# A language-model tower on one core: shared passes in attention and experts, and inverse roots spread by DMA

### What is the reference?

```python
h = tok(x, ...)                       # below; x: 8 x 512 tokens
h = h + attn(_layernorm(h), ...)      # linear attention: 4 heads of 32, 4 memory slots
h = h + ffn(_layernorm(h), ...)       # 8 experts, 64 -> 128 -> 64, the top two of them weighted
# tok: D = 128, four layers of 128 -> 512 -> 128
x = emb[tokens]
x = x + _fast_memory(x, mask, ...)    # a scan over the sequence
x = _ln(x, norm_g, norm_b)
for i in range(4):
    h = _ln(x, ln_g[i], ln_b[i])
    h = gelu(h @ W1[i] + b1[i]) @ W2[i] + b2[i]
    x = x + h
h = x @ head_W + head_b               # 64 columns
# attn: out = rmsnorm(softmax(q) @ context(softmax(k), v) @ w_out + b_out, g_out) + x
```

### What was edited?

In the layers the inverse roots of units 3 to 31 are stored to DRAM and read back into every partition of an SBUF tile, which the product reads in place of the PSUM bank. Turning and statistics run three units ahead instead of two. In attention three passes that normalize the output become one form with a per-partition scalar, in four pieces, with the gain folded into a second, wider copy of the projection; centring and scaling become one pass in four pieces. In the experts GpSimd takes six of eight low parts. The loops of attention and experts are written out, and the extra semaphore increments of `alone` are gone.

```diff
 # SyncE (new)
+            for j in range(SPREAD_BY_PE, L * B):
+                slot = j % 4
+                sp.wait_ge(rstd_ready, B + j + 1)
+                sp.dma_start(roots_hbm[slot].rearrange("(p t) -> p t", t=NT), rstd[:, slot, :]).then_inc(rstd_stored, 16)
+                sp.wait_ge(rstd_stored, (j - SPREAD_BY_PE + 1) * 16)
+                sp.wait_ge(normed, B + j - 3 + FREE)
+                sp.dma_start(rstd_row[:, slot, :], roots_hbm[slot].partition_broadcast(P)).then_inc(rstd_loaded, 16)
 # VectorE, layers
             def norm_x(j):
-                dve.wait_ge(rstd_bc, j + (B + 1))
-                dve.tensor_tensor(xn[:, j % 2, :], x[:, j % B, :], bank[BB], ALU.mult).then_inc(normed, 1)
+                if j < SPREAD_BY_PE:
...
+                else:
+                    dve.wait_ge(rstd_loaded, (j - SPREAD_BY_PE + 1) * 16)
+                    by_tile = rstd_row[:, j % 4, :].rearrange("p (q t) -> p t q", t=NT)
+                    dve.tensor_tensor(tiles(xn[:, j % 2, :], P), tiles(x[:, j % B, :], P), by_tile,
+                                      ALU.mult).then_inc(normed, 1)
...
-                if j + 2 < L * B:
-                    row_stats((j + 2) % 4, j + (B + 3))
+                if j + 3 < L * B:
+                    row_stats((j + 3) % 4, j + (B + 4))
 # TensorE, layers
             for j in range(L * B):
-                if j + 2 < L * B:
-                    turn(x[:, (j + 2) % B, :], x_ready, j + 3, j + (B + 2))
-                if j + 1 < L * B:
+                if j + 3 < L * B:
+                    turn(x[:, (j + 3) % B, :], x_ready, j + 4, j + (B + 3))
+                if j + 1 < SPREAD_BY_PE:
                     broadcast((j + 1) % 4, j + (B + 1))
 # attention
-                    last = mm(bank[4 * k + 1][:, 2 * P + t * D2:2 * P + (t + 1) * D2], qT[:, k, t * P:(t + 1) * P],
-                              mx_sb[:, k, :])
+                    last = mm(o_view(k)[:, :, t, :], qT[:, k, t * P:(t + 1) * P],
+                              mx_sb[:, k, :].rearrange("p (w c) -> p w c", w=2))
...
-                act.activation(at(h1, b), bank[4 * k + 1][:, 2 * P:4 * P], ACT.Copy).then_inc(o_ready, 1)
+                act.activation(o_sb[:, k, :, :].rearrange("p w n -> p (w n)"), bank[4 * k + 1],
+                               ACT.Copy).then_inc(o_ready, 1)
...
-            def z_of(b, k, v):
-
-                own.wait(v)
-                dve.tensor_tensor(tiles(zf[:, k, :]), tiles(t_sb[:, k, :]), per_tile(at(s0, b), D2),
-                                  ALU.mult).then_inc(z_ready, 1)
+            def z_of(b, k):
+
+                for t in range(NT):
+                    tile = slice(t * D2, (t + 1) * D2)
+                    last = dve.tensor_scalar(zf[:, k, tile], h0[:, b, :][:, tile], mv0[:, b, :, 0][:, t:t + 1],
+                                             s0[:, b, :][:, t:t + 1], ALU.subtract, ALU.mult)
+                last.then_inc(z_ready, 1)
...
             def scaled_output(b, k):
 
                 dve.wait_ge(r2_ready, b + 1)
-                own.inc(dve.tensor_tensor(tiles(t_sb[:, k, :]), tiles(at(h1, b)), per_tile(r2[:, k, :], D2), ALU.mult))
-
-            def gained_output(b, k, v):
-                own.wait(v)
-                own.inc(dve.tensor_tensor(tiles(t_sb[:, k, :]), tiles(t_sb[:, k, :]), row64(R_GOUT), ALU.mult))
-
-            def add_base(b, k, v):
                 dve.wait_ge(res_ready, b + 1)
-                own.wait(v)
-                dve.tensor_tensor(at(h1, b), t_sb[:, k, :], at(h0, b), ALU.add).then_inc(h1_ready, 1)
...
+                for t in range(NT):
+                    tile = slice(t * D2, (t + 1) * D2)
+                    last = dve.scalar_tensor_tensor(h1[:, b, :][:, tile], o_sb[:, k, 1, tile], r2[:, k, t:t + 1],
+                                                    h0[:, b, :][:, tile], ALU.mult, ALU.add)
+                last.then_inc(h1_ready, 1)
 # experts
+LO_BY_DVE = (0, 4)
+LO_BY_POOL = tuple(e for e in range(E) if e not in LO_BY_DVE)
...
+            def hidden_lo(n):
+
+                slot = n % NSLOT
+                pool.wait_ge(hwhi_act, n + 1)
+                pool.tensor_tensor(hw_lo(slot), hw[:, slot, :], hw_hi[:, slot * S:(slot + 1) * S].bitcast(fp32),
+                                   ALU.subtract).then_inc(hwlo_pool, 1)
+
+            for n in range(UNITS):
+                if n % E in LO_BY_POOL:
+                    hidden_lo(n)
...
-            with dve.Fori(0, B // 2 - 1) as g:
-                dve_experts(g, True)
-            dve_experts(B // 2 - 1, False)
+            for n in range(UNITS + 6):
+                if n < UNITS:
+                    dve_job(n)
+                if 1 <= n <= UNITS and (n - 1) % E in LO_BY_DVE:
+                    hidden_lo(n - 1)
+                if n % E == SKEW + 2 and n >= E:
+                    output(n // E - 1)
```

More of the change, by code:

```diff
@@ L43 @@
 FREE = 1
-TURN_OWN = 20 + 4 * NT
 SKEW = 3
 AHEAD = 5
+SPREAD_BY_PE = 3
 HALF = B // 2
@@ L71, with units_before @@
 NCON = 466
+LO_BY_DVE = (0, 4)
+LO_BY_POOL = tuple(e for e in range(E) if e not in LO_BY_DVE)
+UNITS = B * E
+def units_before(n, of):
+    return n // E * len(of) + sum(e < n % E for e in of)
 class Own:
     def __init__(self, engine, semaphore):
-        self.engine, self.semaphore, self.base, self.n = engine, semaphore, 0, 0
+        self.engine, self.semaphore, self.n = engine, semaphore, 0
     def inc(self, instruction):
@@ L82, in inc @@
         self.n += 1
-        return self.base + self.n
+        return self.n
     def wait(self, value):
         self.engine.wait_ge(self.semaphore, value)
[L88 to L95, removed]
 def build(nc, tok_in, emb_in, wupd_in, wf_in, w1_in, w2_in, headw_in, cols_in, rows_in, cons_in,
@@ L194, in build @@
         KEXP = S + NMEM
+        roots_hbm = nc.dram_tensor("roots", (4, P * NT), fp32).ap()
         weights_space = w_all[:, :, :, :, :, :].rearrange("p l w f h n -> p (l w f h n)")
@@ L352, in _ @@
             load("wqkv", wqkv_raw[:, :], wqkv_in)
-            load("wout", wout[:, :], wout_in)
+            load("wout", wout[:, 0:D2], wout_in)
             load("memv", memv[:, :], memv_in)
@@ L358, in _ @@
             load("eb2", eb2_raw[:, :], eb2_in)
[L360 to L365, removed]
+            for j in range(SPREAD_BY_PE, L * B):
[5 more added lines that the diff above has]
+                sp.dma_start(rstd_row[:, slot, :], roots_hbm[slot].partition_broadcast(P)).then_inc(rstd_loaded, 16)
+            for b in range(B):
+                sp.wait_ge(out_ready, b + 1 + FREE)
+                dst = out_hbm[b, :, :].rearrange("(t p) c -> p t c", p=P)
+                sp.dma_start(dst, tiles(h1[:, b, :])).then_inc(stored[b % 2], 16)
             sp.wait_ge(stored[0], 16 * (B // 2))
@@ L441, in residual_base @@
             def residual_base(b, k):
[L443 removed]
+                v = own.inc(pool.tensor_tensor(r0_in[:, k, 0:NT], mv0[:, b, :, 1], eps_row[:, 0:NT], ALU.add))
                 own.wait(v)
                 own.inc(pool.tensor_tensor(r0_in[:, k, NT:2 * NT], r0_in[:, k, 0:NT], mhalf[:, 0:NT], ALU.pow))
[L446 removed]
+                v = own.inc(pool.tensor_tensor(tiles(xc[:, k, :]), tiles(h0[:, b, :]), per_tile(mv0[:, b, :, 0], D2),
                                                ALU.subtract))
@@ L451, in residual_base @@
                 pool.wait_ge(z_ready, b + 1)
-                alone(pool, "pool")
                 own.wait(v)
-                alone(pool, "pool")
-                pool.tensor_tensor(at(h0, b), at(h0, b), xc[:, k, :], ALU.add).then_inc(res_ready, 1)
+                pool.tensor_tensor(h0[:, b, :], h0[:, b, :], xc[:, k, :], ALU.add).then_inc(res_ready, 1)
             def output_norm(b, k):
@@ L489, in _ @@
             pool.memset(w_pad[:, :, 4 * E:P], 0.0).then_inc(pad_zeroed, 1)
-            with pool.Fori(0, B // 2 - 1) as g:
-                own.enter(g, 2 * 8)
+            for g in range(B // 2 - 1):
                 pool_turn(g, True)
-                own.leave(B // 2 - 1)
             pool_turn(B // 2 - 1, False)
+            def hidden_lo(n):
[6 more added lines that the diff above has]
+                    hidden_lo(n)
         @block.scalar
@@ L652, in _ @@
             act_turn(0, True, False)
-            with act.Fori(1, B // 2 - 1) as g:
+            for g in range(1, B // 2 - 1):
                 act_turn(g, True, True)
@@ L697, in copy_gates, with copy_sum, gelu, hidden_hi @@
                                ACT.Copy).then_inc(gates_copied, 1)
[L700 to L727, removed]
+            def copy_sum(b):
+                act.wait_ge(y_done, b + 1)
+                act.activation(y_sb[:, b % 2, :], bank[6 + b % 2], ACT.Copy).then_inc(y_copied, 1)
+            def gelu(n):
+                act.wait_ge(e1_done, n + 1)
+                act.activation(hg[:, n % NSLOT, :], bank[n % 4], ACT.Gelu,
+                               bias=eb1_fold[:, n % E:n % E + 1]).then_inc(eg_done, 1)
+            def hidden_hi(n):
+                slot = n % NSLOT
```

(159 more changed lines are left out.)

126 lines of the change are left out of this document (31 added, 95 removed).

### What does the profiler show before the change?

The page is one execution under the profiler, slowest core; times in us unless marked ns, Lnnn a source line. Parts: engine busy times, 40 slices in busy tenths (PEclk is TensorE's granted clock), DMA queues, the critical chain, the costliest instruction groups (busy, mean ns, idle before and its releaser), DMA issues.

```text
span 508.5 us, 7061 instructions
## 1 busy us (share of the span) xinstructions
PE 439.5 (86%) x2081; PEld 361.9 (71%) x2081; DVE 381.7 (75%) x931; ACT 323.7 (64%) x530; POOL 156.3 (31%) x368
## 2 busy tenths in 40 slices
PE   3857579999999999999999959686868499999996
PEld 2754368888888888888889948575756367878774
DVE  4965665888888888888875974877775778989894
ACT  1135375888888888888894143443337388989893
POOL 0236543233333333333301772637273200000000
PEclk9986797999999999999997566665668589999999
DMA  6500000000000000000000000000000000000000
GB/s 240 218 1 0 1 1 1 1 1 1 0 1 0 2 1 2 0 1 0 1 0 2 1 1 1 1 0 1 0 0 1 1 1 11 10 10 10 10 12 21
DMA packets 7477, 7.22 MB, mean 14 GB/s; under 512 B 5140, under 2 KB 5912, under 8 KB 7192
## 3 DMA queue, kind: packets, MB, share of 16 engines
q1 hardware_dynamic: 7448, 6.87, 4.1%
HBM read 5.82 MB, written 1.05 MB: 14 GB/s over the span
## 4 chain that ended last, share of the span: by engine, by line
PE 71%; DVE 12%; ACT 9%; issue 5%; POOL 2%; DMA 0%; DVEq 0%; SPq 0%; ACTq 0%; POOLq 0%
PE ps L1246 60%; PE ps L1267 3%; PE ps L1275 3%; ACT w_all L712 2%; PE ps L1403 2%; PE ps L1440 1%; ACT hid L706 1%; PE ps L1553 1%; DVE stats L797 1%; DVE x L821 1%; DVE st L1028 1%; DVE st L934 1%; DVE qmax L977 1%; ACT x L595 1%; DVE hid L1216 1%
## 5 line engine op out<-in xcount | busy, mean ns | idle before, releaser
L867 DVE TENSOR_TENSOR hid_lo<-hid,hid_hi 128x1024 fp32r<-128x1024 f32 x64 | 78.4, 1225 | 46.6 <-ACT hid_hi L562 46.6
L557 ACT ACTIVATE hid<-ps,b_fold 128x512 f32<-128x512 f32 x128 | 83.8, 682 | 37.2 <-PE ps L1246 37.2
L1246 PE MATMUL ps<-xn_hi,w_all 128*128 128x512 f32 x256 | 90.2, 414 | 0.0
L1246 PE MATMUL ps<-hid_hi,w_all 128*128 128x512 f32 x256 | 84.2, 390 | 0.0
L562 ACT ACTIVATE hid_hi<-hid 128x1024 fp32r<-128x1024 f32 x64 | 67.8, 1060 | 2.0
L1246 PEld LDWEIGHTS ps<-xn_hi,w_all 128*128 128x128 f32 x256 | 50.0, 195 | 10.0
L1246 PEld LDWEIGHTS ps<-hid_hi,w_all 128*128 128x128 f32 x256 | 48.2, 188 | 10.4 <-DVE hid_lo L867 0.4
L1246 PE MATMUL ps<-xn_lo,w_all 128*128 128x512 f32 x128 | 51.3, 401 | 0.0
L706 ACT ACTIVATE hid<-ps,eb_fold 128x512 f32<-128x512 f32 x64 | 43.9, 689 | 10.2 <-PE ps L1246 10.2
L1246 PE MATMUL ps<-hid_lo,w_all 128*128 128x512 f32 x128 | 49.8, 389 | 0.0
L1216 DVE TENSOR_TENSOR hid<-hid,ps 128x512 f32<-128x512 f32 x64 | 43.6, 682 | 6.4 <-ACT hid L706 6.3
(11 more groups left out here) (221 smaller groups left out, 905.1 us busy)
## 6 DMA issues: line engine op xcount, KB each, us to landing
hh<-in_tokens SPq DMA_DIRECT2D x8, 256.0 KB, 8.0
hid<-in_w SPq DMA_DIRECT2D x2, 1024.0 KB, 8.9
out<-hh SPq DMA_DIRECT2D x8, 128.0 KB, 2.0
ew_raw<-in_expert_w SPq DMA_DIRECT2D x1, 512.0 KB, 10.1
ew_raw<-in_expert_w SPq DMA_DIRECT2D x1, 256.0 KB, 10.3
cons<-in_constants SPq DMA_DIRECT2D x1, 233.0 KB, 2.6
wqkv_raw<-in_w_qkv SPq DMA_DIRECT2D x1, 192.0 KB, 10.6
rows<-in_rows SPq DMA_DIRECT2D x1, 100.5 KB, 3.0
```

Source lines behind the costliest of these rows:

```text
L557: act.activation(hid[:, j % 2, f, :], bank[f], ACT.Gelu, bias=b1_fold[:, j // B * F + f:j // B * F + f + 1]).then_inc(gelu_done, 1)
L867: dve.tensor_tensor(hid_lo[:, j % 2, 2 * p:2 * p + 2, :], hid[:, j % 2, 2 * p:2 * p + 2, :], hid_hi[:, j % 2, 2 * p:2 * p + 2, :].bitcast( ...
L1246: return pe.matmul(out, lhsT, rhs, start=start, stop=stop)
```

### How fast was the old version?

| | before |
|---|---|
| time, median of 3 | 505.76 us (505.65 to 506.64) |
| profiled execution: its time, its span | 510.27 us, 508.5 us |
| busy over the span: PE, DVE, ACT, POOL | 439.5, 381.7, 323.7, 156.3 us |
| layers, 145 to 205 us: PE, DVE, ACT busy of 60 us | 60.0, 48.5, 49.4 us, clock 1.00 |
| attention, 345 to 375 us: PE, DVE, ACT busy of 30 us | 21.1, 23.4, 12.3 us, clock 0.61 |
| experts, 420 to 508 us: PE, DVE, ACT busy of 88 us | 79.4, 75.4, 72.3 us, clock 1.00 |
| GpSimd's chain from statistics to root, one row | about 2.6 us |
| sum_q to sum_q of the next turn, from 346.88 to 372.51 us | 25.6 us |

### What was predicted before the run?

The prediction took TensorE to bound the layers, VectorE the end of attention's turns, and VectorE, ScalarE and TensorE nearly level in the experts. Sum: 505.8 - 10.4 - 3.4 - 1 = 491 us, range 481 to 502.

### What happened to the run time?

Change in run time: -3.5%.

| | before | after |
|---|---|---|
| time, median | 506.20 us (505.65 to 507.66) | 488.38 us (486.69 to 490.28) |
| ratio, 95% interval | | 0.9645 (0.9597 to 0.9693) |
| profiled execution: span | 508.5 us | 488.5 us |
| layers end (last residual) | 271.5 us | 256.4 us |
| from there to the first sum_q | 26.7 us | 27.0 us |

The stages are cut at starts of instructions in the two timelines. Of 20.0 us between the spans, the layers gave 15.1 and the turns of attention 6.6; what lies between and after took back 1.7, 0.4 of it in the experts. The profiled execution of the kernel before took 510.27 us, more than any of the four timed ones, so the spans lie further apart than the medians (17.8 us).

A forecast was written before the change was run, and what follows sets the result against it.

The forecast's parts named there:

- The broadcasts off TensorE: Layers: taking four broadcasts of 0.36 us per unit off TensorE in 29 of 32 units saves 10.4 us.
- the round trip: Layers: roots' store and load through DRAM, 2.0 and 3.0 us, plus GpSimd's chain, 2.6, hidden within nearly two units, 12 us.
- The rival: Layers: DRAM round trip in series on one queue takes 7 us a unit, adding 19 us, about 521 us; slower: chance 0.08.
- Attention: Attention's turns: 0.6 us for each of four turns and 1 us for loops written out, 3.4 us gained.
- shorter passes: End of an attention turn on VectorE: eight short passes take about 1.2 us instead of 2.5; 0.6 us a turn counted.
- the loops: Attention: writing out the loops gains 1 us.
- Experts: cancellation: Experts: VectorE's relief and GpSimd's 1.26 us subtraction in the chain to the second product cancel, 0 to 2 us gained.
- The feared slowing of VectorE: Experts: GpSimd slows VectorE while both work, 0.75 instead of 0.42 us.

### Why was the prediction right about the time, and where its parts were not?

The forecast was 491 us, 481 to 502, from 505.8. Measured were 488.4 us and a ratio of 0.9645 (0.9597 to 0.9693). The main cause of the gain is the layers: with them alone put back as before the kernel took 499.25 us, 10.9 more than with the change. That the sum came so near is in part luck. The layers gave 10.9 us against a forecast of 10.4, but with less from the broadcasts and with the end of a stall that the sum did not have; and in the experts a gain and a loss that it did not have cancelled.

**The broadcasts off TensorE: right mechanism, a little smaller.** The prediction counted 29 units times 0.36 us, 10.4 us. TensorE has no idle time in a steady unit of the layers, and without the four broadcasts a unit went from 6.34 to 5.97 us. With the broadcasts put back, and nothing else, the kernel took 495.85 us, so they are worth 7.5 us by the medians and 9.1 between like points of the two traces. Part of the missing microsecond is three waits of TensorE for VectorE's low part of a row, 0.23, 0.43 and 0.23 us; the rest was not taken apart. The prediction had VectorE too light here: its product grew from 0.67 to 1.09 us, its busy time from 48.5 to 54.5 of 60 us, and the chain through VectorE and ScalarE now takes as long as TensorE's work. So taking still more off TensorE alone would give little in this kernel; that is an argument from the trace, and no run tried it.

**The early stall: missed.** The prediction took the lead of three units only as cover for the round trip. In the kernel before, TensorE stood 2.71 us in the third unit for the fourth unit's root from GpSimd, its clock fell to 0.54, and the unit took 12.14 us. With the broadcasts put back but the lead of three units kept, that unit took 6.49 us. With the lead at two again the wait was back (2.81 us) and the unit took 9.38 us, at full clock, so the lead is worth 2.9 us without the fall of the clock. The time rose by 3.4 us at the medians, less than the spread of the timed runs (494.16 to 500.16 and 498.05 to 501.59). The page before already showed the fall, as a granted clock of 7 tenths in the seventh of its forty slices, between slices of 9.

**The rival did not happen, but the roots were less early than forecast.** The rival had the store and load in series on one queue take 7 us and hold up every unit. They took 1.4 and 4.0 us, against the 2.0 and 3.0 taken from like transfers, and were issued every 6 us. VectorE waited for them once, 0.2 us. The forecast had 2.6 us of GpSimd's chain and 5.0 of transfers, 7.6 in all, against 12 us until the product. GpSimd's chain took 5.2 us after the change, as its operations stand while VectorE works on two operands in SBUF. From the end of the statistics to the landed root are some 11 us, and the product comes 11.9 us after them. It held by about 0.8 us, where the prediction had counted on 4.

**Attention: the size near, half of the reason missing.** The prediction had 3.4 us, 0.6 a turn from shorter passes and 1 us from the loops. With attention's arithmetic put back the kernel took 492.07 us, 3.7 more than with the change, and the loops written out were worth 0.8 us over three turns (74.3 to 73.5). The shorter passes at the end of a turn are worth 0.44 us a turn, in every turn of every trace (from TensorE's transpose of k to the next sum_q 5.02 us with the old passes, 4.58 with the new); eight short ones took 1.65 us, not 1.2, against 2.1 before. But the turns became 2.0 us shorter than with the old arithmetic, 22.6 against 24.5 us in the mean. The larger part, 1.5 us a turn, goes with TensorE's clock, which the sum did not have. Every turn of every run has either 0.63 to 0.64 of it and 24.2 to 25.6 us, or 0.72 to 0.74 and 21.4 to 23.6 us. With the whole of the new arithmetic all twelve turns of four kernels are of the second kind; with the old one all six of two kernels are of the first, loops written out or not. In the slower turns TensorE's transposes of z, and the first q, k and v products behind them, run at half clock, in the faster the transposes at full: eight of them took 1.9 us before and 1.04 after. With only the attend narrow again, and the output gain left out, two of three turns stayed fast and one fell back, and the time was 491.28 us. So the width is not what alone decides. Which of the new parts moves the clock, and why a turn falls to one side, stays open.

The Trainium skill, "TensorE: Matmul & The Clock Gate", section "What's actually happening", says that activity releases the throttle. By that rule, a busier TensorE should keep the better clock, and the trace agrees only in part: with the attend narrow again one of three turns fell back, but another was the shortest of all, 21.37 us.

**Experts: cancellation right, in other terms.** The prediction had 0 to 2 us gained, GpSimd's longer subtraction (1.26 us) against VectorE's relief. The stage went from 98.9 to 99.3 us. With all subtractions on VectorE the kernel took 485.5 us, 2.9 less than with the change, the stage 95.3 us, and a row 10.64 us instead of 11.05. So VectorE's relief bought nothing: it idled 26 of 70 us with it. What cancelled GpSimd's share were the written-out loops, which the prediction had not put in the experts at all. In the kernel before a row took 10.6 us, and 11.8 each of the three times a loop turn ended in it: 3.5 us in all, as the stage shows too (98.9 to 95.3). The move to GpSimd is a loss of 2.9 us by the medians and 4.0 in the traces. The feared slowing of VectorE did not come: its product took 0.69 us, as before (0.68), with the gate read from PSUM.

By the medians: 7.5 us from the broadcasts, 3.4 from the lead, 3.7 from attention's arithmetic, and 3.2 are left of 17.8. The experts do not explain them, since they gave nothing in the traces, and attention's loops gave about 0.8 us. The rest is not placed. It is no more than the noise of the medians allows: the parts were each measured once against the changed kernel, each with an interval of 1.3 to 3.2 us to either side.

### What carries over to other kernels?

Where the busiest engine spends time on moving small values about, a DMA through DRAM can do it at little cost, if the statistics are taken early enough for the chain that makes them and for store and load (5.2 and 5.4 us here) to land first. Count that chain as it runs in the new kernel, beside engines that are busier than before. The lead may be worth something by itself, so look at the first few units and not only at the steady ones. Read the granted clock beside every stage: a stage that is bound in turn by several engines can change by 1.5 us a turn through the clock alone. To tell the two apart, compare stretches within a turn that stand wholly on one engine. Relief for an engine pays only if the work does not land, slower, on the chain that sets the pace.

### What did the runs show of the hardware that was not expected?

- VectorE's 128x512 product took 1.09 us with its second operand read from SBUF at steps of 16 bytes, and 0.67 with that operand read in order from PSUM. SBUF alone is not the reason: VectorE's subtraction of the same size with both operands read in order from SBUF took 0.69 us. The Trainium skill, "SBUF — State Buffer", section "Door 1: The DMA port swizzle", says that SBUF has 16-byte lines and that each access that crosses to a new one pays a penalty. The trace agrees, 1.09 against 0.67, but no run took the step away alone.
- In the layers an operation of GpSimd that starts while VectorE works on two SBUF operands ends only behind it. An operation of 0.20 us took 1.00 while VectorE's product ran. VectorE's and GpSimd's timelines after the change:

```profile
184.37 1.09 DVE L857 TENSOR_TENSOR xn<-x,rstd_row 128x512 f32<-128x512 f32 x1
```

```profile
184.53 1.00 POOL L407 TENSOR_TENSOR var_in<-stats 128x4 f32<-128x4 f32 x1 [0.82 <-DVE stats L789]
```

  GpSimd's ends at 185.53 us, 0.07 behind VectorE's. With the bank in PSUM the same operation took 204 ns in the mean. One that began at 187.99 us, before VectorE's two-operand subtraction of 188.41, took the same 1.01 us as before the change. The Trainium skill, "SBUF — State Buffer", section "SBUF: two separate sides", calls the port pair of the two engines an exclusive lock for the whole instruction, and by that rule, the trace agrees. It costs no time here, but it used up most of what the lead of three units had to spare.
- A load that brings one DRAM row of 2 KB to each of 128 partitions (256 KB in all) took 4.0 us; the load of 100.5 KB in the same manner at the start took 3.0.
